# Linear attention's denominators on ScalarE, its quotients one tile later, and the output stored by chunks

### Which function is being tuned?

```python
# linear attention on the normalised input, per head
q_prime = elu(q) + 1.0
k_prime = elu(k) + 1.0
kv_cumsum = cumsum(einsum('bhld,bhle->bhlde', k_prime, v), axis=2)
context = einsum('bhld,bhlde->bhle', q_prime, kv_cumsum)
norm = einsum('bhld,bhld->bhl', q_prime, cumsum(k_prime, axis=2))
output = context / (norm[..., None] + 1e-6)
output = output.reshape(b, l, e) @ out_w + out_b

# the end of the feed-forward block
ff = moe_out * coef[:, 0:1] + rm * coef[:, 1:2]
return x + ff.reshape(b, s, d)
```

### Which lines change?

ScalarE adds the constant to the denominators of a chunk (an activation with a bias tile EPS that GpSimd sets), and VectorE takes the reciprocals and multiplies after the sums of the next chunk's first tile; the last chunk's follow the last tile. RED has two buffers. The single store at the end, with its block, is replaced by four stores of one chunk each, issued inside the experts' block of the second feed-forward stage, each after the last addition to its chunk. The list of the stage's semaphores, which gains "eps" and "rden", is left out below.

```diff
@@ -1174,6 +1174,12 @@
                     sp.wait_ge(s["yse"], RING + j + 1)
                     sp.dma_start(ys[bass.ds(j * P, P), :], YSS[:, bass.ds(j * D, D)]).then_inc(s["stored"], 16)
                 sp.wait_ge(s["stored"], 16 * SLOT_TILES)
+                if tag == "second":
+                    for c in range(CHUNKS):
+                        sp.wait_ge(s["acc"], 2 * CHUNKS + c + 1)
+                        sp.dma_start(out[0, CHUNK * c:CHUNK * c + CHUNK, :].rearrange("(t p) d -> p t d", p=P),
+                                     X[:, CHUNK * c:CHUNK * c + CHUNK].rearrange("p (t d) -> p t d", d=D)).then_inc(s_out, 16)
+                    sp.wait_ge(s_out, 16 * CHUNKS)
 
             @block.gpsimd
             def _(pool):
@@ -1321,7 +1327,8 @@
                     a = slice(P * t, P * t + P)
                     ins = dve.scalar_tensor_tensor(out=X[:, a], in0=YG[:, a], scalar=R[:, 8 * 16 + t:8 * 16 + t + 1], in1=X[:, a],
                                                    op0=ALU.mult, op1=ALU.add)
-                ins.then_inc(s["acc"], 1)
+                    if t % CT == CT - 1:
+                        ins.then_inc(s["acc"], 1)
 
             @block.scalar
             def _(act):
@@ -1481,8 +1488,9 @@
         DEN = arena(10928, CT * H)
         RDEN = arena(10992, CT * H)
         BLOCK = arena(11056, N1)
+        EPS = arena(11200, 1)
         PROD = arena(4096, N)
-        RED = arena(16768, CT * N1)
+        RED = [arena(16768 + CT * N1 * i, CT * N1) for i in range(2)]
         TB = [bank(0), bank(1)]
         G = [bank(2, 3), bank(5, 3)]
 
@@ -1507,10 +1515,11 @@
                 norm_pool(pool, s, 1)
 
                 pool.memset(BLOCK, 1.0).then_inc(s["made"], 1)
+                pool.memset(EPS, 1e-6).then_inc(s["made"], 1)
                 pool.wait_ge(s["made"], 1)
                 pool.affine_select(out=BLOCK, in_=BLOCK, compare_op=ALU.is_ge, fill=0.0, base=0,
                                    pattern=[[-DH, H], [0, E1]], channel_multiplier=1).then_inc(s["made"], 1)
-                pool.wait_ge(s["made"], 2)
+                pool.wait_ge(s["made"], 3)
                 pool.affine_select(out=BLOCK, in_=BLOCK, compare_op=ALU.is_ge, fill=0.0, base=DH - 1,
                                    pattern=[[DH, H], [0, E1]], channel_multiplier=-1).then_inc(s["made"], 1)
                 def products(t):
@@ -1524,7 +1533,7 @@
                 def state(t):
                     pool.wait_ge(s["own"], t + 1)
                     if t == 0:
-                        pool.wait_ge(s["made"], 3)
+                        pool.wait_ge(s["made"], 4)
                         pool.tensor_tensor(STATE[0], OWN[0], BLOCK, ALU.mult).then_inc(s["state"], 1)
                     else:
                         pool.tensor_tensor(OWN[t % 2], OWN[t % 2], BLOCK, ALU.mult).then_inc(s["state"], 1)
@@ -1578,24 +1587,21 @@
                         dve.wait_ge(s["red"], t)
                     dve.tensor_tensor(hed(PROD), hed(C[t % 2][:, 0:N]), q, ALU.mult).then_inc(s["prod"], 1)
                     dve.wait_ge(s["prod"], t + 1)
-                    if t and t % CT == 0:
-                        dve.wait_ge(s["o"], t // CT)
-                    dve.tensor_reduce(RED[:, N1 * (t % CT):N1 * (t % CT) + N1], PROD.rearrange("p (n d) -> p n d", d=DH), AX.X,
+                    if t >= 2 * CT and t % CT == 0:
+                        dve.wait_ge(s["o"], t // CT - 1)
+                    dve.tensor_reduce(RED[t // CT % 2][:, N1 * (t % CT):N1 * (t % CT) + N1], PROD.rearrange("p (n d) -> p n d", d=DH), AX.X,
                                       ALU.add).then_inc(s["red"], 1)
 
                 def other_tiles(t):
-                    red = RED[:, N1 * (t % CT):N1 * (t % CT) + N1]
+                    red = RED[t // CT % 2][:, N1 * (t % CT):N1 * (t % CT) + N1]
                     dve.wait_ge(s["red"], t + 1)
                     dve.tensor_tensor(red, red, C[t % 2][:, N:N + N1], ALU.add).then_inc(s["den"], 1)
 
                 def quotients(c):
-                    red = RED.rearrange("p (n e) -> p n e", e=E1)
-                    done = CT * (c + 1) - 1 + 2 * c
-                    dve.wait_ge(s["den"], done)
-                    dve.tensor_scalar(DEN, red[:, :, DH], 1e-6, None, ALU.add).then_inc(s["den"], 1)
-                    dve.wait_ge(s["den"], done + 1)
-                    dve.reciprocal(RDEN, DEN).then_inc(s["den"], 1)
-                    dve.wait_ge(s["den"], done + 2)
+                    red = RED[c % 2].rearrange("p (n e) -> p n e", e=E1)
+                    dve.wait_ge(s["eps"], c + 1)
+                    dve.reciprocal(RDEN, DEN).then_inc(s["rden"], 1)
+                    dve.wait_ge(s["rden"], c + 1)
                     dve.tensor_tensor(XH[:, CHUNK * c:CHUNK * c + CHUNK].rearrange("p (n d) -> p n d", d=DH), red[:, :, 0:DH],
                                       RDEN.unsqueeze(2).to_broadcast([P, CT * H, DH]), ALU.mult).then_inc(s["o"], 1)
 
@@ -1608,9 +1614,10 @@
                     sums(t)
                     if t:
                         other_tiles(t)
-                    if t % CT == CT - 1:
-                        quotients(t // CT)
-                dve.wait_ge(s["made"], 4)
+                    if t and t % CT == 0:
+                        quotients(t // CT - 1)
+                quotients(CHUNKS - 1)
+                dve.wait_ge(s["made"], 5)
                 for c in range(CHUNKS):
                     a = slice(CHUNK * c, CHUNK * c + CHUNK)
                     dve.wait_ge(s["projected"], CHUNKS + c + 1)
@@ -1658,7 +1665,7 @@
                     elif t == 2:
                         pe.wait_ge(s["prod"], 1)
                     else:
-                        pe.wait_ge(s["den"], t - 2 + 2 * ((t - 2) // CT))
+                        pe.wait_ge(s["den"], t - 2)
                     for a, b in parts:
                         ins = pe.matmul(C[t % 2][:, a:b], UPTO[:, :], KV[t % 3][:, a:b], start=True, stop=True)
                     if t == 0:
@@ -1736,6 +1743,15 @@
                         act.wait_ge(s["state"], 2 * t - 3)
                     act.copy(OWN[t % 2], SUM).then_inc(s["own"], 1)
 
+                def denominators(c):
+                    act.wait_ge(s["den"], CT * (c + 1) - 1)
+                    if c == 0:
+                        act.wait_ge(s["made"], 4)
+                    else:
+                        act.wait_ge(s["rden"], c)
+                    den = RED[c % 2].rearrange("p (n e) -> p n e", e=E1)[:, :, DH]
+                    act.activation(DEN, den, ACT.Identity, bias=EPS).then_inc(s["eps"], 1)
+
                 queries_kept(0)
                 for t in range(TILES):
                     if t + 1 < TILES:
@@ -1744,6 +1760,8 @@
                         queries_kept(t + 1)
                         if 0 < t:
                             sum_kept(t)
+                    if t % CT == CT - 1:
+                        denominators(t // CT)
                 for c in range(CHUNKS):
                     act.wait_ge(s["turned"], CHUNKS + c + 1)
                     if c >= 2:
@@ -1754,17 +1772,12 @@
         attention(False, tag)
         experts(tag)
 
+    s_out = sem("output_stored")
     attention(True)
     ffn("first")
     linear()
     ffn("second")
 
-    s_out = sem("output_stored")
-    with nc.Block() as block:
-        @block.sync
-        def _(sp):
-            sp.dma_start(out.rearrange("b (t p) d -> p (b t) d", p=P), X[:, :].rearrange("p (t d) -> p t d", d=D)).then_inc(s_out, 16)
-            sp.wait_ge(s_out, 16)
     top.close()
 
 
```

More of the change, by code:

```diff
@@ L1468, in linear @@
         s = phase_sems("linear", ("st", "mv", "ve", "rstd", "xh", "turned", "kept", "projected", "v", "relu", "tok", "made", "kv", "c",
-                                  "prod", "red", "den", "o", "qt", "qts", "sum", "own", "state", "oe"))
+                                  "prod", "red", "den", "o", "qt", "qts", "sum", "own", "eps", "rden", "state", "oe"))
         W, B = LW, LB
```

### What does the profiler show before the change?

How to read it: one execution, slowest core, us unless ns; L and a number is a source line. 1 busy time by engine, 2 the same in 40 slices (tenths; PEclk the granted TensorE clock), 3 DMA queues, 4 the chain that set the end, 5 groups by cost and what they waited for, 6 DMA issues and landing times. The chain is left out here.

```text
span 2256.5 us, 37131 instructions
## 1 busy us (share of the span) xinstructions
PE 2009.4 (89%) x13792; PEld 678.6 (30%) x13801; DVE 1813.2 (80%) x2234; ACT 1621.8 (72%) x3297; POOL 323.1 (14%) x590
## 2 busy tenths in 40 slices
PE   6878999977999999999987966789999999999876
PEld 3322222331222222222236743312222222222375
DVE  7778899639999999999923478799999999997333
ACT  5667888763888888888873421458888888888533
POOL 2211101132000000000013256500000000000122
PEclk9989999997999999999998979879999999999888
DMA  4310000003000000000011100230000000001011
GB/s 104 74 25 2 2 1 2 1 10 61 11 1 1 1 1 1 1 1 1 1 43 51 39 5 1 29 52 2 1 1 1 1 1 1 1 1 39 6 59 54
DMA packets 42232, 39.04 MB, mean 17 GB/s; under 512 B 6086, under 2 KB 34851, under 8 KB 42067
## 3 DMA queue, kind: packets, MB, share of 16 engines
q1 hardware_dynamic: 40018, 32.63, 7.1%
q0 software_dynamic: 2048, 4.20, 0.6%
HBM read 14.52 MB, written 7.86 MB: 10 GB/s over the span
## 5 line engine op out<-in xcount | busy, mean ns | idle before, releaser
L782 DVE TENSOR_REDUCE MX<-PS 128x2 f32<-128x1024 f32 (+2 forms) x1344 | 1526.7, 1181 | 107.7 <-PE PS L710 71.2
L840 ACT ACTIVATE AR<-PS 128x512 f32<-128x512 f32 (+2 forms) x2688 | 1349.6, 589 | 210.1 <-PE PS L730 208.3
L710 PE MATMUL PS<-KT,QT 48*128 48x512 bf16 (+3 forms) x2688 | 844.5, 386 | 65.1 <-DVE MX L782 53.8
L730 PE MATMUL PS<-QT,KT 51*128 51x512 bf16 (+2 forms) x2688 | 800.7, 378 | 44.5 <-ACT AR L840 11.7
L743 PE MATMUL PS<-AR,V 128*9 128x512 f32 (+3 forms) x5376 | 688.7, 584 | 3.2 <-ACT AR L840 2.2
L730 PEld LDWEIGHTS PS<-QT,KT 51*128 51x128 bf16 x2688 | 202.8, 94 | 779.4 <-ACT AR L840 646.5
L710 PEld LDWEIGHTS PS<-KT,QT 48*128 48x128 bf16 x2688 | 187.9, 94 | 310.3 <-DVE MX L782 288.9
L743 PEld LDWEIGHTS PS<-AR,V 128*9 128x9 f32 x5376 | 80.1, 88 | 161.3 <-issue 136.2
L801 POOL CAST MP<-NM 128x16 bf16<-128x16 f32 x48 | 9.5, 199 | 744.3 <-DVE NM L789 744.3
L828 POOL TENSOR_TENSOR XH<-AR,RC 128x128 f32<-128x128 f32 x48 | 19.5, 407 | 605.6 <-PE PS L730 480.5
L1350 ACT ACTIVATE AR<-PS,AR 128x128 f32<-128x128 f32 x192 | 54.4, 372 | 41.9 <-PE PS L1402 41.9
(11 more groups left out here) (217 smaller groups left out, 1342.1 us busy)
## 6 DMA issues: line engine op xcount, KB each, us to landing
KT<-AR SPq DMA_DIRECT2D x36, 128.0 KB
QT<-AR SPq DMA_DIRECT2D x48, 96.0 KB
QT<-in_L_ffn_W_dram SPq DMA_DIRECT2D x2, 2048.0 KB, 8.3
AR<-slot_in_dram SPq DMA_DIRECT2D x12, 256.0 KB, 4.3
slot_out_dram<-AR SPq DMA_DIRECT2D x48, 64.0 KB, 1.5
W2S<-in_L_ffn_W_dram SPq DMA_DIRECT2D x8, 256.0 KB, 4.9
slot_in_dram<-AR SPq DMA_DIRECT2D x1, 1536.0 KB, 7.3
QT<-AR SPq DMA_DIRECT2D x96, 6.0 KB
```

The lines of the kernel that those rows point to most:

```text
L710: ins = pe.matmul(dst, q, k, start=True, stop=not diagonal)
L730: pe.matmul(dst[:, lo:CHUNK], k, q, start=True, stop=True).then_inc(s["filled"], 1)
L782: dve.tensor_reduce(mx_[:, i % 2, tt, 2 * pair:2 * pair + 2, part], src, AX.X, ALU.max).then_inc(s["max"], 1)
L840: act.activation(dst, bank(bank_of[n])[:, lo:CHUNK], ACT.Exp, scale=SCALE).then_inc(s["drained"], 1)
```

### What were the times without the change?

| what | value |
|---|---|
| time, median of 3 runs | 2262.11 us (2260.20 to 2266.39) |
| the profiled execution: its own time | 2258.21 us |
| the profiled execution: its span | 2256.5 us |
| busy, share of the span: TensorE (PE) | 89% |
| VectorE (DVE) | 80% |
| ScalarE (ACT) | 72% |
| GpSimd (POOL) | 14% |
| granted TensorE clock, mean | 0.95 |
| linear stage, 1341 to 1355 us: DVE busy | 13.59 of 14.00 us |
| the same: POOL busy | 13.69 of 14.00 us |

### What was expected?

The prediction took VectorE to bound the linear stage while the tiles run. From 2262.1 us it took 2.9 for the store and added 1.1 for the later projection: 2260.3, rounded to 2260 us, range 2254.5 to 2265.

### Faster or slower?

About level: a run takes 0.25% less time than it did.

The changed kernel took 2258.44 us (median of 20 runs, 2253.42 to 2261.64) against 2263.84 us for the kernel before, run beside it (20 runs, 2256.71 to 2271.56). The ratio is 0.9975 with an interval of 0.9965 to 0.9985: 5.4 us faster by the medians, 3.4 to 7.9 us by the interval.

What follows compares the result with a forecast made beforehand.

Steps and rivals of the forecast that it cites:

- VectorE bounds the linear stage, and only a few microseconds are at stake: Linear stage, some 60 us: VectorE works almost without a gap while tiles run; attention, most of the span, is left alone.
- The loop ends about 3 us sooner, by the constant's additions alone: Linear stage's tiles: moving the 3.2 us of constant additions off VectorE ends the last sums' addition at 1391.7, not 1394.7.
- can meet GpSimd as before: Linear stage: the quotient's multiply, 692 to 1983 ns, stays on VectorE and can meet GpSimd as before, one tile later.
- ScalarE copies the projection's first chunk later, and the stage ends 1.1 us later: End of linear stage: first copy at 1392.3 instead of 1391.2, so the output projection ends near 1402.2 instead of 1401.1.
- The store gives 2.9 us: Last store: the last 256 KB land in 2.2 us instead of 5.1 us for 1024 KB, the earlier chunks leaving during gathers.
- The way to the other side: Multiply caught behind GpSimd's 4.51 us addition, earlier stores delaying gathers 2 us: about 2266 us; slower by over 0.3% given 0.05.

### Why the prediction's total held while two of its steps missed

The main cause of the measured gain of 5.4 us (3.4 to 7.9 by the interval) is the loop over the tiles of the linear stage: VectorE's quotients (the additions of the constant, the reciprocals and the multiplies behind every fourth tile) take 4.2 us less there, as the additions are gone and the multiplies meet GpSimd's products only briefly, and TensorE, which before stood still behind them and then ran at a lower clock, no longer holds VectorE up (3.2 us). The loop took 60.9 us in an execution of the kernel before that lay at the median of its runs, and 52.3 us after. The projection behind the loop took back most of it, 7.9 us, and the store at the end won 3.2 us. These traces sum to -8.6 + 7.9 - 3.2 = -3.9 us, within the measured interval; the remaining 1.5 us lie in no stretch that the change aims at and stay unexplained.

- *VectorE bounds the linear stage, and only a few microseconds are at stake.* Right about the size: the time forecast was 2260 us, the measured one 2258.44, and the ratio is 0.9975 (0.9965 to 0.9985). That VectorE bounds the loop holds after the change, where it was busy for 51.27 of 53.00 us; before, waits of VectorE for TensorE took 3.2 us of the loop, and the forecast had no term for them.
- *The loop ends about 3 us sooner, by the constant's additions alone.* That the long additions wait for GpSimd was read rightly: the longest, of 2.24 us, began together with a GpSimd product of 2.17 us. The sign was right too, the size not: 5.1 us against the trace that the forecast was read from (57.4 to 52.3) and 8.6 us against a second trace of the same kernel, whose execution is nearer the median (60.9). The step that failed is that the quotient's multiply "can meet GpSimd as before": it put the change of the multiplies, and of the waits behind them, at nothing. In the second trace the additions took only 1.0 us in three chunks; the multiplies took 6.5 us, and fell to 3.3, as they met only the end of GpSimd's products (1.10 us each, 0.69 undisturbed). The waits for TensorE behind them, 3.2 us, vanished too: before, a caught multiply held up VectorE's next additions and GpSimd's next product, TensorE waited for both, for 3.3 to 3.6 us, and its granted clock was 0.76 in the stretches behind; after, it waited 1.2 to 1.6 us there, and the clock stayed at 1.00.
- *What shortens the loop.* Either half of the linear stage's change was enough, in one trace each. With the constant back on VectorE but the quotients at the later place the loop took 53.8 us; with ScalarE's addition but the quotients at the old place 53.6 us. In the second case ScalarE also holds GpSimd back (by 1.35 us in the first chunk), and all three multiplies of the loop took 0.83 us instead of 2.0 to 2.5. In the first case one multiply still took 1.98 us and TensorE stood still for 3.16 us behind it, but its clock stayed at 1.00 and VectorE did not wait; so what both have in common is that TensorE kept its clock (1.00 and 0.98 in the mean over the loop). The second buffer of sums is in both, and no run has it alone; VectorE stood still for 0.6 us in all ahead of its 16 reductions both in the traces of the kernel before and after, so it is not seen to matter.
- *GpSimd stands in the way of VectorE's long operations.* The traces show it: a multiply that started 0.74 us after a GpSimd product of 2.18 us ended 0.55 us after it, instead of taking 0.69 us. The Trainium skill (SBUF — State Buffer, section "SBUF: two separate sides") states the rule: VectorE and GpSimd share a pair of ports that is locked for a whole instruction, also by a VectorE operation with two SBUF inputs where the GpSimd operation reads SBUF, and the loser blocks. By that rule the multiply, with both inputs in SBUF, is an operation to watch, and the trace agrees.
- *ScalarE copies the projection's first chunk later, and the stage ends 1.1 us later.* The delay was seen rightly: the copy started 0.35 us behind the end of the last tile's addition, 0.6 us was forecast. The cost was mis-sized. The step took the projection to run at its old pace, 2.3 us a chunk; it took 3.6 us, since TensorE stood still for 4.03 us first and its granted clock was 0.50, its 1.2 GHz level, from 1397 to 1407 us. The projection grew by 7.9 us: 3.8 us by the later start of the first copy, which the forecast had (about 4), and 4.1 us by the slower pace behind it, which it put at nothing. With the last chunk's constant alone put back on VectorE the projection took 6.1 us again, and the kernel 2252.29 us, 6.1 us less than the changed one. The clock was 0.50 in the projection of the three traced kernels in which TensorE stood still for 4.0 us ahead of it, and 1.00 in the five others.
- *The store gives 2.9 us.* Right, 3.2 us by the traces: from the last multiply to the end 6.2 us before, 3.1 us after; the chunks of 256 KB landed in 2.5 us (median), where 2.2 was forecast. With the single store put back the changed kernel took 2261.33 us, 2.9 us more by the medians, though the two intervals of the ratio overlap. The earlier stores did not visibly hold up the gathers: ahead of the last multiplies VectorE waited 4.7 to 5.4 us for gathers in the five traces with chunk stores, and 4.4 to 5.1 us in the three with the single store.
- *The way to the other side*, a multiply caught behind GpSimd's long addition of 4.5 us, did not occur: the third chunk's multiply began at 1382.47, 3 us ahead of that addition (1385.46).

That the total came out within 2 us was luck in part: the two errors in the linear stage, about 5.6 us too little won in the loop and 3.8 us too little lost in the projection, partly cancelled, and the forecast set out from 2262.1 us, where the kernel before measured 2263.84 beside the changed one. Of the gain itself the forecast had 1.8 us, and 5.4 were measured. What stays open: the chunk stores alone measured 5.4 to 11.1 us faster than the kernel before, more than the 3.2 us that the trace shows for them; by their ratios the store alone (8.2 us) and the linear stage alone (3.8 us) add up to about 12 us, and the two together gave 5.7; and the unchanged stretches differ from execution to execution by up to 6.8 us, so traces of single executions can't settle the rest.

### What carries over to other kernels?

An operation that becomes ready last should not stand in an engine's queue ahead of work that is ready earlier: here one addition of 0.41 us ahead of ScalarE's copies cost 7.9 us, by a standstill of TensorE and by the lower clock that followed it. Where VectorE and GpSimd run loops beside each other, look at the longest execution of each short operation, not only at the median: here the multiply with two SBUF inputs waited in most chunks, and the one-input addition of the constant took 0.22 us undisturbed and up to 2.24 beside a GpSimd product. A third engine that holds one of the two in step can keep the collisions short, as ScalarE did here. Before reading a gain of a few microseconds from one trace, ask whether that execution is a typical one.

### What did the runs show of the hardware that was not expected?

- The same code took 57.4 us in one execution and 60.9 in another for the loop of the linear stage, by how VectorE's and GpSimd's operations happened to meet and by TensorE's clock: in the loop the additions took 3.0 us in the first and 1.0 in the second, the multiplies 3.7 and 6.5, and VectorE's waits for TensorE 1.1 and 3.7. In the kernel after, the three multiplies of the loop agree within 10 ns (1.10 us each).
- Behind the standstill of 4.03 us, TensorE's granted clock was 0.50 through the ten microseconds of the projection from 1397 to 1407 us. At that clock eight matmuls of 128x128 in f32 took 2.08 us, at 1.00 they took 1.16 us.
- The length of a standstill of TensorE alone did not tell whether its clock fell: in the loop of the kernel before, the sums behind a standstill of 3.40 us took 2.18 us in one execution, and those behind one of 3.26 us took 3.76 us in another.
- VectorE's reciprocals took 0.54 to 0.56 us in every chunk of the traces compared here, also beside a running GpSimd product; the multiply right behind them was the one that waited.
